# Products on 64 rows and on one row become 128-row products

## The diff under test

The last 64 channels of Wo get two planes of 128 rows, each half zero, so that the product takes all 128 rows of the tile. The bias rows of both routers and b2 are split into f16 high and low rows on partitions 0 and 32 (routers) or 64 and 96 (b2) of a tile that is zero elsewhere, and a bias product is `pick` (128x128, f16: rows 0 and 32 are 1, rows 64 and 96 are 1/64) with that tile. The setup gets the operations on VectorE that make them.

```diff
-        wo = sb("wo", [P, 2, C])
+        wo = sb("wo", [P, 3, C])
...
-        bias_rows = sb("bias_rows", [33, C])
-        experts_b, b2 = bias_rows[0:E0, :], bias_rows[32:33, :]
+        bias_rows = sb("bias_rows", [65, C])
+        experts_b, b2 = bias_rows[0:E0, :], bias_rows[64:65, :]
+        bias_w = sb("bias_w", [P, E0 + E1 + C], F16)
+        pick = sb("pick", [P, P], F16)
+        ROUTER0, ROUTER1, B2 = bias_w[:, 0:E0], bias_w[:, E0:E0 + E1], bias_w[:, E0 + E1:E0 + E1 + C]
...
-            for bias in (experts_b, router0_b[:], router1_b[:]):
+            for bias in (experts_b, router0_b[:], router1_b[:], b2):
                 nc.vector.tensor_scalar(bias, bias, WSCALE, None, ALU.mult).then_inc(proj_dve, 1)
+            nc.vector.memset(wo[C1:P, 1, :], 0.0).then_inc(proj_dve, 1)
+            nc.vector.memset(wo[0:C1, 2, :], 0.0).then_inc(proj_dve, 1)
+            nc.vector.memset(bias_w[:], 0.0).then_inc(proj_dve, 1)
+            nc.vector.memset(pick[:], 0.0).then_inc(proj_dve, 1)
+            dve.wait_ge(proj_dve, 12)
+            for row, w in ((0, 1.0), (32, 1.0), (64, 1.0 / WSCALE), (96, 1.0 / WSCALE)):
+                nc.vector.memset(pick[row:row + 1, :], w).then_inc(proj_dve, 1)
+            split = ((router0_b[:], ROUTER0, 0), (router1_b[:], ROUTER1, 0), (b2, B2, 64))
+            for bias, dst, row in split:
+                nc.vector.tensor_copy(dst[row:row + 1], bias).then_inc(proj_dve, 1)
+            dve.wait_ge(proj_dve, 19)
+            for bias, dst, row in split:
+                nc.vector.tensor_tensor(dst[row + 32:row + 33], bias, dst[row:row + 1], ALU.subtract).then_inc(proj_dve, 1)
...
-                    last = nc.tensor.matmul(dst, ones[0:1, :], bias, start=False, stop=True)
+                    last = nc.tensor.matmul(dst, pick[:], bias, start=False, stop=True)
...
-                        last = nc.tensor.matmul(bank_of(s, t), big_b[s][b * C1:(b + 1) * C1, CHUNK + h * P:CHUNK + (h + 1) * P],
-                                                wo[b * C1:(b + 1) * C1, 1, :], start=False, stop=True)
+                        last = nc.tensor.matmul(bank_of(s, t), big_b[s][:, CHUNK + h * P:CHUNK + (h + 1) * P], wo[:, 1 + b, :],
+                                                start=False, stop=True)
...
-                        last = by_token(bank[:, 2, t * E0:(t + 1) * E0], halves("router0", 0, E0), s, t, router0_b[:])
+                        last = by_token(bank[:, 2, t * E0:(t + 1) * E0], halves("router0", 0, E0), s, t, ROUTER0)
...
-                    nc.tensor.matmul(bank_of(s, k), ones[32:33, :], b2, start=True, stop=False)
+                    nc.tensor.matmul(bank_of(s, k), pick[:], B2, start=True, stop=False)
...
-                        last = by_token(bank[:, 2, t * E1:(t + 1) * E1], halves("router1", 0, E1), s, t, router1_b[:])
+                        last = by_token(bank[:, 2, t * E1:(t + 1) * E1], halves("router1", 0, E1), s, t, ROUTER1)
```

More of the change, by code:

```diff
@@ L298, in lm_tower @@
         loads += [
-            (wo[C1:P, 1, :], a["WoT"][P:C, :]), (wu[C1:P, 1, :], a["wu"][P:C, :]),
+            (wo[C1:P, 2, :], a["WoT"][P:C, :]), (wu[C1:P, 1, :], a["wu"][P:C, :]),
             (wvf[:], a["WvfT"].rearrange("(j p) c -> p j c", p=P)),
@@ L666, in _ @@
             dve.wait_ge(norm_dve, NORM_STEPS)
-            dve.wait_ge(proj_dve, 7)
+            dve.wait_ge(proj_dve, 22)
             dve.wait_ge(const_dve, 3)
@@ L1048, in _ @@
             pe.wait_ge(const_dve, 3)
-            pe.wait_ge(proj_dve, 7)
+            pe.wait_ge(proj_dve, 22)
             pe.wait_ge(norm_dve, NORM_STEPS)
```

## The program it belongs to

```python
# L0_attn
x = x + sr * y @ Wo_a.T                      # 192 channels in, 192 out
# L0_ffn: router of 8 experts
scores = jnp.einsum('bsh,eh->bse', x, router_w) + router_b
# L1_attn
h2 = jax.nn.gelu(h2 @ W1 + b1, approximate=False) @ W2 + b2
# L1_ffn: router of 3 experts
routing_probs = jax.nn.sigmoid(x @ router_w + routing_bias)
```

## Baseline

| | |
|---|---|
| time, median of 3 | 1729.69 us (1728.92 to 1731.67) |
| profiled execution | 1729.96 us, span 1728.2 us |
| mean granted TensorE clock | 0.851 of full |
| TensorE products busy | 1334.2 us, 77% |
| VectorE busy | 1053.0 us, 61% |
| ScalarE busy | 566.7 us, 33% |
| chain that ended last | PE 53%, DVE 22%, issue 18%, ACT 4%, POOL 2% |

### Profiler output for the unedited kernel

One profiled execution on the slowest core, in us unless ns is written; L12 is line 12 of the kernel. 1 busy time (PEld: TensorE's weight loads), 2 busy tenths in 40 slices (PEclk: granted clock), 3 DMA queues, 4 the chain that ended last, 5 costly groups with the idle time before them and its releaser, 6 DMA issues.

```text
span 1728.2 us, 19770 instructions
## 1 busy us (share of the span) xinstructions
PE 1334.2 (77%) x7394; PEld 895.8 (52%) x7394; DVE 1053.0 (61%) x2119; ACT 566.7 (33%) x773; POOL 220.4 (13%) x300
## 2 busy tenths in 40 slices
PE   5778732657897689867986699769976997699778
PEld 2334311425564657554756475536653765476645
DVE  2555647277657675767476746784678467746423
ACT  2545431214422342243324232423251415241221
POOL 5000021211021102010201120022002200100000
PEclk9999855776899689968996799779977997699779
DMA  9999700000000000000000000000000000000000
GB/s 229 263 257 266 188 10 0 10 1 0 1 11 10 1 1 11 10 0 1 11 10 1 2 11 10 1 1 11 1 10 0 11 1 10 1 1 1 10 1 10
DMA packets 113501, 59.68 MB, mean 35 GB/s; under 512 B 54907, under 2 KB 110500, under 8 KB 113412
## 3 DMA queue, kind: packets, MB, share of 16 engines
q1 hardware_dynamic: 109076, 52.14, 12.0%
q0 software_dynamic: 4336, 6.36, 1.5%
HBM read 55.34 MB, written 3.15 MB: 34 GB/s over the span
## 4 chain that ended last, share of the span: by engine, by line
PE 53%; DVE 22%; issue 18%; ACT 4%; POOL 2%; DVEq 0%; DMA 0%; POOLq 0%; ACTq 0%
PE ps L1060 19%; PE ps L1066 7%; PE ps L1252 5%; PE ps L1216 5%; PE ps L1142 3%; PE ps L1228 3%; PE ps L1200 2%; DVE ws L784 2%; PE ps L1103 2%; DVE stab L907 2%; DVE tok L889 1%; PE ps L1068 1%; DVE xh L736 1%; ACT xh L489 1%; DVE big_b L807 1%
## 5 line engine op out<-in xcount | busy, mean ns | idle before, releaser
L1060 PE MATMUL ps<-xh,wcat 128*128 128x512 f16 (+1 forms) x1800 | 399.8, 382 | 48.4 <-DVE xh L736 45.3
L1060 PEld LDWEIGHTS ps<-xh,wcat 128*128 128x128 f16 (+1 forms) x1800 | 168.3, 103 | 250.1 <-DVE xh L736 51.7
L1103 PE MATMUL ps<-ident,norm 128*64 128x128 f32 (+1 forms) x384 | 69.3, 339 | 166.3 <-DVE norm L688 94.0
L590 ACT ACTIVATE big_a<-ps 128x512 f32<-128x512 f32 x96 | 57.3, 597 | 340.5 <-PE ps L1060 340.4
L1066 PE MATMUL ps<-wcat,xh 128*128 128x384 f16 (+3 forms) x1120 | 151.3, 274 | 13.1 <-DVE xh L736 9.1
L377 POOL TENSOR_TENSOR rstd<-rstd,half 128x4 f32<-128x4 f32 x64 | 69.5, 1086 | 699.6 <-DVE rstd L684 696.6
L1103 PEld LDWEIGHTS ps<-ident,norm 128*64 128x64 f32 (+1 forms) x384 | 51.8, 155 | 180.9 <-DVE norm L688 99.3
L610 DVE TENSOR_TENSOR ws<-ws 128x2688 f32<-128x2688 f32 x28 | 82.8, 2958 | 96.4 <-ACT ws L455 96.4
L1252 PE MATMUL ps<-down,big_b 128*128 128x192 f32 x768 | 134.9, 328 | 6.6 <-DVE big_b L999 6.6
L1252 PEld LDWEIGHTS ps<-down,big_b 128*128 128x128 f32 x768 | 125.2, 190 | 15.0 <-DVE big_b L999 10.5
L999 DVE TENSOR_TENSOR big_b<-ps,big_a 128x512 f32<-128x512 f32 x96 | 66.4, 691 | 105.0 <-PE ps L1060 98.8
(11 more groups left out here) (216 smaller groups left out, 2114.9 us busy)
## 6 DMA issues: line engine op xcount, KB each, us to landing
big_a<-in_embeddings SPq DMA_DIRECT2D x14, 1344.0 KB, 11.1
big_b<-in_embeddings SPq DMA_DIRECT2D x14, 1344.0 KB, 11.3
tok<-in_wcat SPq DMA_DIRECT2D x7, 494.5 KB, 7.9
tok<-in_wcat SPq DMA_DIRECT2D x14, 247.2 KB, 4.8
out<-tok SPq DMA_DIRECT2D x8, 384.0 KB
big_a<-in_lora_a SPq DMA_DIRECT2D x14, 112.0 KB, 7.3
big_b<-in_lora_a SPq DMA_DIRECT2D x14, 112.0 KB, 7.2
down<-in_down POOLq DMA_DIRECT2D x1, 1152.0 KB, 12.3
```

The lines of the kernel that those rows point to most:

```text
L590: nc.scalar.activation(big_a[s][:, at_:at_ + CHUNK], bank[:, 0, :], ACT.Silu, scale=1.0 / WSCALE).then_inc(*ex_act.step(s))
L1060: last = nc.tensor.matmul(dst, w, xh[s][0:rows, plane, t0:t1], start=(n == 0), stop=(n == len(terms) - 1))
L1103: last = nc.tensor.transpose(bank[0:chans.stop - chans.start, src[part], t * P:(t + 1) * P], NX[s][:, t, chans], ident[:])
```

## A guess before measuring

TensorE was taken to set the pace where the change acts: Wo 12, b2 20 and routers 17 us, together 49 us; a quarter off for VectorE's limits left 37 us, so 1693 us, range 1680 to 1710.

## Measured

Faster: a run takes 2.6% less time than it did.

| | before | with the change |
|---|---|---|
| time, median | 1730.68 us (4 runs, 1728.92 to 1733.19) | 1684.18 us (4 runs, 1682.45 to 1689.66) |
| ratio, 95% interval | 1 | 0.9736 (0.971 to 0.9762) |
| profiled execution, span | 1729.96 us, 1728.2 us | 1682.45 us, 1680.6 us |
| TensorE products busy | 1334.2 us | 1282.5 us |
| VectorE busy | 1053.0 us | 1055.8 us |

The change saves 46.5 us, 2.6%. First the page of the profile after: busy times, and the chain by engine.

What follows compares the result with a forecast made beforehand.

Steps and rivals of the forecast that it cites:

- a change of rows between products costs the overlap of weight load and product: Wo pairs alternating 128 and 64 rows: 0.65 us at 128 rows throughout, 0.39 us saved, 32 times, 12 us.
- 2.67 to 2.05 us with its twelve products: b2 bias on TensorE: one f16 bias and twelve products at 1.96 us save 0.62 us, 32 times, 20 us.
- a tile from 0.52 to 0.25 us: Router tile: six f16 products replace the 0.31 us bias and five at 0.21; 0.27 us saved, 64 times, 17 us.
- A quarter lost where VectorE sets the pace: Where VectorE's chain limits the half-pass, a faster TensorE only waits longer; a quarter of 49 us taken off, leaving 37.
- the scan that I named: VectorE's scans ahead of Wo, given as the example of where a faster TensorE only waits longer.
- The way to end slower: Loss sits in f32 products; TensorE idles before scans end, clock falls sooner, 1 us at 8 chunks: 1737 us; slower 0.02.
- the new VectorE operations, 17 by the forecast, fit into the wait for the gathered rows: Setup: some 17 small VectorE operations should fit into TensorE's 11.2 us wait for the first embeddings, until 227.4 us.

## Afterwards

### Why the prediction was right

Forecast were 1693 us, 37 less, in a range of 1680 to 1710; measured were 1684.18, 46.5 less (ratio 0.9736, 0.971 to 0.9762).

The main cause is the one forecast: TensorE, which sets the pace where the change acts, takes 6.9 us less in each of 8 half-passes for the products in question, and 4.8 us of it arrive (176.1 to 171.3 us a half-pass), about 39 of the 46.5 us. That the 37 came so close is in part luck: the sum of the savings was too small (49 us for 55) and so was the part lost (12 us for 16), and the rest of what was measured comes from a place in memory that the forecast didn't see.

- **Wo: a change of rows between products costs the overlap of weight load and product, 12 us in all.** Right in mechanism and size. A pair takes 0.65 us instead of 1.04, and Wo padded alone gave 11.8 us. Putting the 64-row products behind the 128-row ones, with no padding, brought sixteen records from about 4 to 2.43 us (7 us of the time): it is the alternation, not the 64 rows.
- **b2: 2.67 to 2.05 us with its twelve products, 20 us.** Right in size (2.07), but of 19 us only some 5.5 arrive: with b2 changed alone the kernel took 12.0 us less, some 6.5 of them by the place of the tiles (below), and TensorE waited 13.6 us longer in all for VectorE's norm (100.0 us for 94.0), its next operand (13.3 for 9.1) and the scan (36.3 for 32.9).
- **Routers: a tile from 0.52 to 0.25 us, 17 us.** The term that was mis-sized. I priced the five f16 products at the 0.21 us that they took behind a one-row f32 bias. That bias had slowed them: behind a 128-row one they take 0.12 to 0.13, the tile 0.15, and the term is 24 us. With the routers changed alone the half-pass was 3.2 us shorter, and the kernel 27 us faster when the place of the tiles is taken off its 33.5, so all of it arrives.
- **Rows or type.** For the biases the change of rows is only about half of the cause: with f16 biases on one row b2 took 2.34 us and a router tile 0.32, with f32 biases on 128 rows 2.29 and 0.35, with both changed 2.07 and 0.15.
- **A quarter lost where VectorE sets the pace.** 2.1 of 6.9 us a half-pass were lost, three tenths, and 1.5 of the 2.1 show as longer waits: 6.8 us in all for VectorE's norm, 4.2 for the operand after b2, but only 0.6 at the scan that I named. Nor is it a quarter of each part: Wo and the routers lost next to nothing, b2 most of its gain.
- **The way to end slower: the loss sits in f32 products, and the clock falls sooner.** Neither came: f32 products of 64 rows that follow each other took 0.11 us a record, and the mean granted clock stayed at 0.85 (0.851, 0.850). No row gives the 1 us a chunk that this was priced at.
- **Setup: the new VectorE operations, 17 by the forecast, fit into the wait for the gathered rows.** They do (the wait is 11.1 us, before 11.2); by the counts of VectorE's instructions, 2134 and 2119, they are 15. What the prediction didn't see is that the new tiles push the tiles of the table stream from 32 bytes past a multiple of 64 onto one. 32 unused bytes ahead of them alone made the kernel before 6.5 us faster (ratio 0.9976, 0.9962 to 0.9991). With the same bytes in the changed kernel its tiles begin 32 past a multiple again, and it gained 39.9 us over the kernel before instead of 46.5 (ratio 0.9772, 0.9754 to 0.979). So the change itself is worth some 40 us, close to the 37 forecast; the rest, some 7 us of 46.5, is a side effect.

Left open: whether row or type is worth more in the biases. The run with one-row f16 biases had its tiles on the multiple of 64 and the one with f32 biases hadn't; less 6.5 us for that, they gained some 32 and 26 us, while their half-passes (173.2 and 172.7 us) stand the other way round; but the 173.2 is read from the slowest execution of its run, 1705.20 us against a median of 1696.47.

### What to carry to other kernels

Price a short product with its neighbours: here a one-row or 64-row product between 128-row ones made the next products pay too (twelve took 2.15 us instead of 1.96 behind a one-row bias), and zero rows that keep the row count constant, or an order that groups equal shapes, took that away. A gain at TensorE counts only up to the next engine's wait: of three savings here those of the routers and Wo arrived, and of b2's 19 us some 5.5. And when a change adds tiles, look at where it pushes the tiles that transfers are written to; a run with a few unused bytes tells that effect from the change's own.

### What the runs showed of the hardware that I had not expected

- Loads of 112 KB to tiles that begin on a multiple of 64 bytes landed in 6.6 to 6.8 us, to tiles 32 bytes past one in 7.2 to 7.4 us, in all ten profiles, and TensorE's first product on the gathered rows started at 223.9 us in the mean instead of 230.4.
- Eight records of 64-row f32 products of 192 columns that follow each other, the first four on the lower and the last four on the upper 64 rows, took 0.86 us, 0.11 a record, less than the 0.163 of 128-row ones. Why wasn't tested.
- A bias of one row slows five 8-column f16 products behind it from 0.12 to 0.21 us, whether it is f32 or f16.
